# The convolution products behind the y sum of the last chunk, in a macaron Mamba kernel

**Profile.** The page is one execution under the profiler, slowest core; times in us unless marked ns, Lnnn a source line. Parts: engine busy times, 40 slices in busy tenths (PEclk is TensorE's granted clock), DMA queues, the critical chain, the costliest instruction groups (busy, mean ns, idle before and its releaser), DMA issues. The chain is left out here.

```text
span 792.7 us, 9694 instructions
## 1 busy us (share of the span) xinstructions
PE 585.5 (74%) x3095; PEld 459.7 (58%) x3095; DVE 702.0 (89%) x984; ACT 540.2 (68%) x1207; POOL 564.1 (71%) x382
## 2 busy tenths in 40 slices
PE   2667778777778868687787788586877868766555
PEld 1244566666556747576575667475766746656434
DVE  6432999999999999999999999999999999999642
ACT  3554867777777677867767776778677667784452
POOL 4341678686868777878868687777788786888531
PEclk9678888999988979889998989898899989998877
DMA  3004251424141513333232414132323224330000
GB/s 83 1 7 140 81 168 57 164 85 138 64 156 56 173 53 117 110 110 102 105 88 69 160 55 170 56 114 106 105 99 127 62 81 146 136 130 8 1 13 14
DMA packets 30063, 73.58 MB, mean 93 GB/s; under 512 B 3291, under 2 KB 13628, under 8 KB 30012
## 3 DMA queue, kind: packets, MB, share of 16 engines
q1 hardware_dynamic: 29024, 72.53, 27.8%
q10 hardware_dynamic: 988, 0.43, 0.2%
HBM read 70.33 MB, written 2.62 MB: 92 GB/s over the span
## 5 line engine op out<-in xcount | busy, mean ns | idle before, releaser
L369 POOL TENSOR_TENSOR hC<-hs,BC 128x1024 f32<-128x1024 f32 x128 | 359.9, 2812 | 28.7 <-DVE hs L727 27.8
L727 DVE TENSOR_TENSOR_SCAN hs<-dA_ps,dBx 128x512 f32<-128x512 f32 x176 | 211.1, 1207 | 0.0
L464 ACT ACTIVATE dA_ps<-dt,negA 128x255 f32<-128x255 f32 x352 | 151.7, 467 | 44.8 <-DVE hs L727 44.4
L707 DVE TENSOR_TENSOR dBx<-BC,dtx_ps 128x1024 f32<-128x1024 f32 x128 | 152.7, 1193 | 0.0
L877 PE MATMUL y_ps<-ident,hC 128*128 128x128 f32 x1024 | 139.9, 285 | 14.6 <-POOL hC L369 14.6
L877 PEld LDWEIGHTS y_ps<-ident,hC 128*128 128x128 f32 x1024 | 124.3, 148 | 26.5 <-POOL hC L369 16.9
L727 DVE TENSOR_TENSOR_SCAN hs<-dA_sb,dBx 128x512 f32<-128x512 f32 x80 | 110.0, 1406 | 0.0
L891 PE MATMUL f_ps<-wguT,xqT 128*128 128x352 f32 x64 | 33.5, 614 | 56.7 <-ACT xc L522 56.7
L361 POOL TENSOR_TENSOR x_xn<-x_q,x_sc 128x256 f32<-128x256 f32 (+1 forms) x22 | 18.3, 830 | 79.9 <-DVE x_q L632 79.9
L994 PE MATMUL f_ps<-wdT,hqT 128*128 128x128 f32 (+1 forms) x384 | 71.2, 336 | 2.7 <-ACT hqT L499 2.7
L919 PE MATMUL a_ps<-nT,inT 128*128 128x256 f32 x256 | 68.7, 429 | 0.0
(11 more groups left out here) (149 smaller groups left out, 1226.6 us busy)
## 6 DMA issues: line engine op xcount, KB each, us to landing
BC<-bc_rows SPq DMA_DIRECT2D x64, 1024.0 KB, 5.7
fx<-in_L_attn_x_dram SPq DMA_DIRECT2D x16, 128.0 KB, 2.1
out_dram<-yo SPq DMA_DIRECT2D x16, 128.0 KB, 1.9
bc_rows<-bc SPq DMA_DIRECT2D x16, 32.0 KB, 1.5
in_raw<-in_L_attn_in_proj_w_dram ACTq DMA_DIRECT2D x1, 256.0 KB
sg<-in_L_ffn_w_down_dram SPq DMA_DIRECT2D x1, 176.0 KB, 4.2
sg<-in_L_ffn_w_gate_dram SPq DMA_DIRECT2D x1, 128.0 KB, 3.7
sg<-in_L_ffn_w_up_dram SPq DMA_DIRECT2D x1, 128.0 KB, 4.1
```

Source lines behind the costliest of these rows:

```text
L369: nc.gpsimd.tensor_tensor(hC[b][:], hs[b][:], C.unsqueeze(2).to_broadcast([P, CN, NH, L]), ALU.mult).then_inc(S["hC_ok"], 1)
L464: last = nc.scalar.activation(dst[:, hh, 1:L], dt[p][:, hh, 1:L], ACT.Exp, scale=negA[:, hh, s:s + 1])
L707: nc.vector.tensor_tensor(dBx[c % 2][:], BC[g][:, 0, at:at + CN, :].unsqueeze(2).to_broadcast([P, CN, NH, L]), dtx_ps[:].unsqueeze(1).to_b ...
L727: nc.vector.tensor_tensor_scan(hs[s][:, j].rearrange(flat), dA.rearrange(flat), dBx[c % 2][:, j].rearrange(flat), 0.0, ALU.mult, ALU.add). ...
```

**Timings so far.**

| what | before |
| --- | --- |
| median of 3 runs | 794.52 us |
| the profiled execution's own time | 794.5 us |
| its span | 792.7 us |
| TensorE matmuls busy | 585.5 us (74%) |
| TensorE weight loads busy | 459.7 us (58%) |
| VectorE busy | 702.0 us (89%) |
| ScalarE busy | 540.2 us (68%) |
| GpSimd busy | 564.1 us (71%) |
| mean granted TensorE clock | 0.879 |
| VectorE idle until ScalarE's copy of dt, from 80 to 700 us | 6.6 us, 7 times |

**Task.**

```python
x = L0_attn_x                                   # 16 sequences x 256 tokens x 128, float32
x = x + 0.5 * ffn(layernorm(x))                 # fp4-quantised gate/up/down, 352 hidden
x = x + mamba(layernorm(x))
x = x + 0.5 * ffn(layernorm(x))

def mamba(x):
    xi, z = split(x @ in_proj_w.T)              # 256 channels each
    xc = silu(causal_conv(xi, conv_w) + conv_b) # 4 taps, per channel
    dt = softplus(...); B, C = ...              # from xc; 16 states
    h[t] = exp(dt*A) * h[t-1] + dt*x*B          # per channel and state
    y[t] = sum over the states of h[t] * C[t]
    y = (y + xc * D) * silu(z)
    return y @ out_proj_w.T
```

**Change tried.** The eight products of the convolution (sixteen matmuls in the trace) and the signal behind them move on TensorE from in front of `sum_states(k, -1)` to directly behind it. The z products stay where they are; nothing changes on the other engines.

```diff
                     last.then_inc(S["z_ps"], 1)
+
+
+                sum_states(k, -1)
+                if k.prep:
                     for hh in range(NH):
                         for q in range(TAPS):
                             last = nc.tensor.matmul(a_ps[:, hh, :], inT[:, hh * TAPS + q, :], nT[:, q:q + L],
                                                     start=(q == 0), stop=(q == TAPS - 1))
                     last.then_inc(S["conv_ps"], 1)
-
-
-                sum_states(k, -1)
                 if k.body:
```

**Estimate beforehand.** The prediction took VectorE to bound the kernel (busy 43.80 of 44.10 us). With the delay absorbed by slack, its sum was 14 sequences times zero; it forecast 794.0 us, range 788.5 to 799.

**After the run.** Run time stayed within half a per cent, up by 0.41%.

| what | before | after |
| --- | --- | --- |
| median of 9 runs | 793.24 us (792.63 to 795.45) | 796.66 us (796.09 to 798.21) |
| ratio, 95% interval | | 1.0041 [1.0031, 1.0051] |
| span of the profiled execution | 792.7 us | 794.8 us |
| mean granted TensorE clock | 0.879 | 0.865 |
| VectorE idle until ScalarE's copy of dt, 80 to 700 us | 6.6 us, 7 times | 9.6 us, 9 times |

The account below looks back on a forecast made before the run.

Parts of the forecast that it names:

- VectorE bounds; work moved on TensorE counts only if VectorE waits.: Mid-run sequence: VectorE busy 43.80 of 44.10 us, so TensorE changes reach the end only by making VectorE wait.
- The convolution ends 0.4 us ahead of its reader, or 1.7 us late at the low clock.: Moved convolution: ends at 422.0 us, or 424.1 at the low clock, against ScalarE's read at 422.40.
- the y sum, which the prediction took as not delayed: Last chunk's y sum on TensorE: claimed to end at 418.42 us as before, with VectorE taking it up much later.
- 4.5 us of slack, more than 1.7 us, so the sum is zero.: ScalarE's first exponential ends at 434.14, its scan starts at 438.60; delay absorbed, 14 sequences times zero.
- The waits for dt, 6.6 us in the kernel before: VectorE's waiting for dt: claimed only as time that could be partly recovered if ScalarE were done earlier.
- The strongest way to a slower kernel: Late convolution shifts gate products and followers 1.7 us; 0.4 us reaches dt in 14 sequences: 800 us. Slower: chance 0.22.
- Gate products now run slow; with a better clock ScalarE would be done earlier.: Shorter idle ahead of gate products (1.51 us for two) could bring a small gain. Faster by over 0.3%: chance 0.25.

**Why the prediction was wrong.**

The main cause of the measured outcome, 796.66 against 793.24 us: in seven sequences in a row the changed kernel makes dt late for VectorE, by two things that meet. The convolution is late (ScalarE reads it 19.0 to 19.4 us behind VectorE's last use of dt), which starts the third hidden piece (the 96-row transposes) 34.3 to 34.6 us behind that use; and from that piece to the softplus sum TensorE runs at the low clock for about half of the way (granted 0.74), which takes 6.6 us instead of 5.0. VectorE can use dt 3.5 us behind the start of the softplus sum, so at 44.3 to 44.6 us, where it takes 43.5 us from one use to the next when nothing holds it up, as in the first of the two runs below; it waits 1.0 to 1.2 us each time. Each of the two was taken away while the other stayed, in whole or in part:

- With the clock held up by four zero products ahead of the third hidden piece, and the convolution still late (19.0 us of waits for it against 22.0), the stretch took 5.0 us in all ten sequences that have the piece in full, the waits for dt fell from 9.6 to 3.6 us, and the kernel took 791.49 us, 0.9964 of the kernel before. The same zero products in the kernel before gave 0.9995.
- With six idle products ahead of the y sum, which brought the convolution back to the full clock (3.62 us instead of 5.39, 2.4 us of waits for it), the third hidden piece started at 32.9 to 33.3 us in the middle of the run (262 to 567 us). Five of the ten sequences still had the slow stretch, and in four of these VectorE did not wait. The waits for dt fell to 2.8 us and the kernel took 794.50 us, 1.0008 of the kernel before.

The kernel before has the slow stretch in five of ten sequences as well (three of the seven). There the pieces start at 31.4 to 33.9 us, and two of the five, at 33.8 and 33.9, end in a wait for dt, of 0.73 and 0.79 us.

- **"VectorE bounds; work moved on TensorE counts only if VectorE waits."** Right. It was busy 42.76 of 44.40 us in the sequence after (43.80 of 44.10 before), and the difference of the kernels lies in its waits.
- **"The convolution ends 0.4 us ahead of its reader, or 1.7 us late at the low clock."** The second was the rule: moving it left TensorE idle ahead of the y sum (2.34 us where it had been 0.92), and the y sum and the convolution ran at the low clock for all or most of their time, 1.97 us and 5.39 us instead of 1.09 and 3.62. So the y sum, which the prediction took as not delayed, ended 0.9 us later, and ScalarE read the convolution 2.1 us later (it waited 2.0 us for it). The size was nearly right.
- **"4.5 us of slack, more than 1.7 us, so the sum is zero."** This is the step that failed, in two ways: the path was the wrong one, and the waits that marked the right one were passed over. The slack was read at an exponential that feeds a scan, which was indeed not late. That exponential belongs to the sequence being scanned and does not need the new convolution. The tight path through the same iteration is another, in TensorE's order: gate products, hidden pieces, y sum, down products, softplus sum, dt. Three zero products, 1.36 us at the full clock, put into that path of the kernel before cost 18.9 us over the run, with a wait at each of the 14 uses of dt between 80 and 700 us. The waits for dt, 6.6 us in the kernel before, were the sign that this path is at its limit; the prediction quoted them only as what might be gained.
- **The clock was treated as a property of the convolution alone.** The sum asked what the convolution costs at either level; it did not ask where else the low stretches would fall once TensorE's idle times had moved. The slow stretch behind the third hidden piece, 6.6 us instead of 5.0, came in three of seven sequences from 309 to 570 us before and in all seven after.
- **"The strongest way to a slower kernel": the shift of 1.7 us, 0.4 us of it reaching dt.** That path carries the delay, but not alone. Where the gate products run at the full clock in both kernels, the late convolution moves the third hidden piece from 32.9 us behind the last use of dt to 34.3, so 1.4 us of the shift arrives there. Where they ran slow before (1.51 us instead of 0.83), the change wins back at them what it loses at the convolution. And with the convolution still late but the stretch behind the hidden piece at the full clock there was no loss. What this path lacked is the low clock on its last part.
- **"Gate products now run slow; with a better clock ScalarE would be done earlier."** Right: the first gate group fell from 33.5 to 28.3 us. In the sequence of which dt is used at 663.42 us before, that wait of 1.80 us is nearly gone after the change (0.08 us). The new order is 0.4% faster once both kernels have the zero products (791.49 against 794.61 us). These two are level up to a use of dt at 578.4 and 578.6 us, and the difference arises between the next two uses, 39.1 us apart against 42.8, where the old order has the wait of 1.80 us. That the gate products are the reason was not isolated.

The sum closes for the two profiled executions, which lie 2.1 us apart: the five intervals between VectorE's uses of dt from 361 us on take 221.80 us after (361.50 to 583.30) and 218.38 before (361.80 to 580.18), 3.42 us more. Ahead of them the changed kernel is 0.3 us in front, and behind them it wins back 1.1 us up to the last use of dt (699.03 us before, 701.09 after), which leaves 2.1 us. That the 3.4 us of the medians arise in the same places is likely, but only one execution of each was profiled.

**What to carry to other kernels.**

When TensorE is off the critical path, look for the path on which it is nearly on it: a wait of the bounding engine that comes in some iterations only (here for dt, 7 times) marks it, and its slack is the one to compare a delay with, not that of the nearest consumer. A reorder that adds no work still moves idle stretches, and with them the stretches at the low clock, also far from the edit; compare the duration of the same matmuls, group by group and stage by stage, before and after, and in all iterations: one pair of sequences shows a slow stretch as new that the kernel before has in half of its sequences. A few zero products put into an idle stretch are a cheap test of whether the clock is the cause, if the same products go into the old kernel as a control.

**What the runs showed of the hardware.**

- The same idle time does not always lead to the same clock. The third hidden piece follows 2.27 us of idle TensorE in both kernels, and within the kernel before the stretch behind it ran at a granted clock of 1.00 in five of ten sequences and of 0.74 in the other five. What else decides it was not settled. Filling another idle stretch, more than 20 us ahead, left the gap ahead of the piece at 2.27 to 2.29 us and changed the slow stretches from seven of ten to five, so it is not the last gap alone.
- Two levels of the clock appear, 1.2 and 2.4 GHz. The y sum of 8 transposes takes 1.04 us at granted clock 1.00 and 1.97 at 0.50; the convolution takes 3.62 us at 1.00 and 5.39 at a mean of 0.67. The Trainium skill, page "TensorE: Matmul & The Clock Gate", section "What's actually happening", says that the array's clock is gated to half by default and that activity opens the gate. The two durations of the y sum, close to one to two, agree with the half rate; the zero products, which kept TensorE at work and were followed by the full clock in all ten sequences, agree with the rest.
- The slow placement was stable. From 317 to 583 us the changed kernel repeats the same pattern every 44.3 to 44.5 us, with the same matmuls at the low clock each time, whereas the intervals of the kernel before wander between 43.0 and 44.2 us over the same stretch. The kernel before with three zero products ahead of its down products settles at the same 44.3 to 44.4 us between uses of dt, with a wait of 1.2 us each time from 367 us on, though the stretch behind its third hidden piece is at granted clock 1.00 there (6.3 us for the longer work). So the even pattern is not peculiar to the slow stretch; a dt that comes late each time is what the two kernels share. What holds the pattern in place was not tried.
